# A recurrence loop on TensorE: 64x32 tiles instead of 64x64, outputs of two steps together, bodies of 8 steps

### Which function is being tuned?

```python
xz = jnp.einsum('bld,ed->ble', x, W_in)
x_inner, z = xz[..., :256], jax.nn.silu(xz[..., 256:])
A = -jnp.exp(A_log)
Bm = jnp.einsum('bld,nd->bln', x, W_B)
Cm = jnp.einsum('bld,nd->bln', x, W_C)
dt = jax.nn.softplus(jnp.einsum('bld,ed->ble', x, W_dt) + b_dt + dt_bias)
denom = 1.0 - dt[..., None] * A / 2.0
A_bar = (1.0 + dt[..., None] * A / 2.0) / denom
B_bar = dt[..., None] / denom

def step(state, inp):                       # 512 times
    A_t, Bb_t, B_t, x_t, C_t, c_t, s_t = inp
    state = A_t * state + Bb_t * B_t[:, None, :] * x_t[:, :, None]
    real, imag = state[..., :16], state[..., 16:]
    state = jnp.concatenate([real * c_t - imag * s_t, real * s_t + imag * c_t], axis=-1)
    return (state, jnp.einsum('bds,bs->bd', state, C_t))
...
```

### Which lines change?

- Every matmul of the scan has an output of 32 partitions instead of 64: eight tiles (2 rows of tiles by 4 columns of tiles) instead of four. There are twice as many instructions per step in `inputs`, `rotate` and `arguments`.
- The outputs of two steps (even, odd) go to different 32-column tiles at the same time, 128 channels at a time: 8 matmuls of 128 columns in each half of an odd step, in place of 4 of 256 columns.
- The groups of steps (`CH`) have 4 steps instead of 8, a body 8 instead of 16. GpSimd builds 4 steps at a time, the output banks are copied out every 8 steps, into two buffers, and ScalarE's queue issues the stores, four for 8 steps, in place of SyncE's two for 16.
- The inputs lie in device memory as blocks of 24 rows per step. Each term is stored twice, for even and odd steps apart: 24 stores of 128 KB for a batch in place of 6 of 256 KB. The inputs of a group of steps are then loaded by 4 transfers.
- The last body is no longer a special case: the loads, builds and arguments go on past step 512 inside the buffers.

```diff
-CH = 8
+CH = 4
 BODY = 2 * CH
...
-                    for c, part in enumerate((0, 1, 2, 0, 1, 0)):
-                        sp.dma_start(d["hdp"][1:, f % 2, c, bass.ds(h * 2 + f // 2, 1), :].rearrange("(q p) a e -> p (q a) e", p=P),
-                                     hparts[:, r, part, :].rearrange("p (q e) -> p q e", e=DI)).then_inc(stored, 16)
-
-                    sp.wait_ge(stored, (h * 4 + f) * 144 + 160)
+                    for term in range(2):
+                        for odd in range(2):
+                            place = h * 2 + f // 2 if odd != term else h + f // 2 * 2
+                            for c, part in enumerate((0, 1, 2, 0, 1, 0)):
+                                row = 12 * term + 6 * (f % 2) + c
+                                out = d["hdp"][1 - term:L + 1 - term, row, bass.ds(place, 1), :].rearrange("(q p o) a e -> o p (q a) e", p=P // 2, o=2)
+                                sp.dma_start(out[odd], hparts[odd::2, r, part, :].rearrange("p (q e) -> p q e", e=DI)).then_inc(stored, 16)
+
+                    sp.wait_ge(stored, (h * 4 + f) * 432 + 448)
                     sp.sem_inc(slot_free, 1)
...
-                    for term in range(2):
-                        lo = 64 * x + 12 * term
-                        steps = d["hdp"][bass.ds(u0 + term, CH)]
-                        sp.dma_start(mv[lo:lo + 12, slot, 0::2, :, :].rearrange("r u o e -> r u (o e)"),
-                                     steps[0::2, :, :, 2 * x:2 * x + 2, :].rearrange("u k c o e -> (k c) u (o e)")).then_inc(mv_loaded[slot], 16)
-                        for o in range(2):
-                            sp.dma_start(mv[lo:lo + 12, slot, 1::2, o, :],
-                                         steps[1::2, :, :, 2 * o + x, :].rearrange("u k c e -> (k c) u e")).then_inc(mv_loaded[slot], 16)
+                    sp.dma_start(mv[lo:lo + 24, slot, :, :, :].rearrange("r u o e -> r u (o e)"),
+                                 d["hdp"][bass.ds(u0, CH), :, 2 * x:2 * x + 2, :].rearrange("u r o e -> r u (o e)")).then_inc(mv_loaded[slot], 16)
...
             def rotate(i, j, half):
 
-                slot, v = j // 8 % 2, j % 8
+                slot, v = j // CH % 2, j % CH
                 cols = slice(half * P, (half + 1) * P)
-                for y in range(2):
-                    for x in range(2):
-                        ins = nc.tensor.matmul(q[64 * y:64 * y + 64, half, x, 0:P], rot[64 * x:64 * x + 64, slot, v, :],
-                                               aq[64 * x:64 * x + 64, j % 4, y, cols], start=False, stop=True)
+                for k in range(2):
+                    for y in range(2):
+                        for x in range(2):
+                            lo = 64 * y + 32 * k
+                            ins = nc.tensor.matmul(q[lo:lo + 32, half, x, 0:P], rot[64 * x:64 * x + 64, slot, v, 32 * k:32 * k + 32],
+                                                   aq[64 * x:64 * x + 64, j % 4, y, cols], start=False, stop=True)
                 ins.then_inc(q_ready, 1)
...
-                for y in range(2):
-                    for x in range(2):
-                        ins = nc.tensor.matmul(ys[64 * y:64 * y + 64, x, 0:DI], cy[64 * x:64 * x + 64, slot, y, 64 * v:64 * v + 64],
-                                               aq[64 * x:64 * x + 64, j % 4, y, :], start=j == 0, stop=j == BODY - 1)
+                for odd in range(2):
+                    for y in range(2):
+                        for x in range(2):
+                            lo, window = 64 * y + 32 * odd, 32 * (2 * w + odd)
+                            ins = nc.tensor.matmul(ys[lo:lo + 32, x, cols], cy[64 * x:64 * x + 64, slot, y, window:window + 32],
+                                                   aq[64 * x:64 * x + 64, (j + odd) % 4, y, cols], start=j == 0 and half == 0, stop=j == BODY - 2,
+                                                   skip_group_check=True)
...
+            def store(n, r, quarter):
+                y, odd = divmod(quarter, 2)
+                if quarter == 0:
+
+                    act.wait_ge(y_banks, n + 2)
+                    act.sem_inc(act_passed, 1)
+                steps = d["y"][bass.ds(n * BODY, BODY), :, y, :, :].rearrange("(v o) k x e -> o v k (x e)", o=2)
+                act.dma_start(steps[odd], yb[32 * quarter:32 * quarter + BODY, r, :, :].rearrange("r x e -> r (x e)")).then_inc(y_stored[r], 16)
+
+            def body(i, r, first=False):
+                for m in range(4):
+                    decay(i * 2 + r, m + 2)
+                    if not first:
+                        store(i * 2 + r - 1, 1 - r, m)
+                copy_out(i, r)
```

More of the change, by code:

```diff
@@ L41 @@
 EPS = 1e-5
-CH = 8
+CH = 4
 BODY = 2 * CH
 NB = L // BODY
-FILL = SLOTS1 // P // NB
+FILL = SLOTS1 // P // NT
 LN2 = float(np.log(2.0))
@@ L290, in phase_steps @@
         hparts = k.sb("hparts", [P, 2, 3, W], BF16)
-        zero = k.sb("zero", [P, DI], BF16)
+        zero = k.sb("zero", [12, 4 * DI], BF16)
         xs = k.sb("xs", [P, TQ, D])
@@ L493, in _ @@
         reduce(small, flat(s.sin_t[:, :, :]), TQ * HALF, 0)
-        reduce(angle_c[:, :], s.cos_c[:, :], L, 1)
-        reduce(angle_c[:, :], s.sin_c[:, :], L, 0)
+        reduce(angle_c[:, :], s.cos_c[:, 0:L], L, 1)
+        reduce(angle_c[:, :], s.sin_c[:, 0:L], L, 0)
         pool.sem_inc(angles_ready, 1)
         pool.wait_ge(sines_ready, 1)
-        step(g.tensor_scalar(s.sin_c[:, :], s.sin_c[:, :], sign_col[:, 0:1], None, ALU.mult))
+        step(g.tensor_scalar(s.sin_c[:, 0:L], s.sin_c[:, 0:L], sign_col[:, 0:1], None, ALU.mult))
     @block.scalar
@@ L506, in _ @@
         nc.scalar.activation(s.sin_t[:, :, :], s.sin_t[:, :, :], ACT.Sin)
-        nc.scalar.activation(s.cos_c[:, :], s.cos_c[:, :], ACT.Sin)
-        nc.scalar.activation(s.sin_c[:, :], s.sin_c[:, :], ACT.Sin).then_inc(sines_ready, 1)
+        nc.scalar.activation(s.cos_c[:, 0:L], s.cos_c[:, 0:L], ACT.Sin)
+        nc.scalar.activation(s.sin_c[:, 0:L], s.sin_c[:, 0:L], ACT.Sin).then_inc(sines_ready, 1)
 def phase_rotation(nc, d, s, ctx, block):
@@ L606, in _ @@
             for half in range(2):
-                ins = nc.vector.tensor_copy(s.c_col[:, half, odd::2], psT[:, half, odd::2])
+                ins = nc.vector.tensor_copy(s.c_col[:, half, odd:L:2], psT[:, half, odd::2])
             ins.then_inc(columns_read, 1)
@@ L644, in phase_scan @@
         mv, st, zeros = s.mv, s.st, s.zeros
-        rot = k.sb("rot", [P, 2, 8, 64])
-        tmp = k.sb("tmp", [P, 8, 64])
-        cy = k.sb("cy", [P, 2, 2, 8 * 66])
+        rot = k.sb("rot", [P, 2, CH, 64])
+        tmp = k.sb("tmp", [P, CH, 64])
+        cy = k.sb("cy", [P, 2, 2, CH // 2 * 66])
         a = k.sb("a", [P, RING_A, 2, DI])
         aq = k.sb("aq", [P, 4, 2, DI])
-        yb = k.sb("yb", [P, 2, DI])
+        yb = k.sb("yb", [P, 2, 2, DI])
         args = k.ps("args", [P, 2, 512])
@@ L667, in _, with load_args, load_inputs @@
             sp.dma_start(mask2[:, :], d["mask2"]).then_inc(loaded, 16)
-            def load(c, slot):
+            def load_args(c, slot):
+                sp.dma_start(s.marg[96:120, slot, :, :],
+                             d["lnp"][:, :, bass.ds(c * CH, CH), :].rearrange("c b u e -> (c b) u e")).then_inc(arg_loaded[slot], 16)
+            def load_inputs(c, slot):
                 u0 = c * CH
-                sp.dma_start(s.marg[96:120, slot, :, :],
-                             d["lnp"][:, :, bass.ds(u0, CH), :].rearrange("c b u e -> (c b) u e")).then_inc(arg_loaded[slot], 16)
@@ L674, in load @@
                 for x in range(2):
-                    sp.dma_start(st[64 * x:64 * x + 24, slot, :, :, :].rearrange("r u s n -> r u (s n)"),
+                    lo = 64 * x
+                    sp.dma_start(mv[lo:lo + 24, slot, :, :, :].rearrange("r u o e -> r u (o e)"),
+                                 d["hdp"][bass.ds(u0, CH), :, 2 * x:2 * x + 2, :].rearrange("u r o e -> r u (o e)")).then_inc(mv_loaded[slot], 16)
+                    sp.dma_start(st[lo:lo + 24, slot, :, :, :].rearrange("r u s n -> r u (s n)"),
@@ L686, in store @@
[L686 to L692 removed]
             for slot in range(2):
[L695 removed]
+                load_args(slot, slot)
+                load_inputs(slot, slot)
@@ L697, in _, with body @@
             wiped = d["rows1"].rearrange("(n p j) e -> n p j e", p=P, j=FILL)
-            sp.dma_start(wiped[0], zeros[:, :, :]).then_inc(filled, 16)
-            with sp.Fori(0, NB - 1) as i:
-                sp.dma_start(wiped[bass.ds(i + 1, 1)].rearrange("a p j e -> (a p) j e"), zeros[:, :, :]).then_inc(filled, 16)
+            def body(i):
                 for slot in range(2):
@@ L704, in _ @@
                     sp.wait_ge(arg_ready, (c + 1) * (CH // 2))
+                    sp.sem_inc(sp_passed, 1)
+                    load_args(c + 2, slot)
                     sp.wait_ge(mv_used, c + 1)
[L706 to L710, removed]
+                    sp.sem_inc(sp_passed, 1)
+                    load_inputs(c + 2, slot)
```

(122 more changed lines are left out.)

14 lines of the change are left out of this document (7 added, 7 removed).

### Where does the old version spend its time?

How to read it: one execution, slowest core, us unless ns; L and a number is a source line. 1 busy time by engine, 2 the same in 40 slices (tenths; PEclk the granted TensorE clock), 3 DMA queues, 4 the chain that set the end, 5 groups by cost and what they waited for, 6 DMA issues and landing times. The chain is left out here.

```text
span 2188.4 us, 69676 instructions
## 1 busy us (share of the span) xinstructions
PE 1356.3 (62%) x24537; PEld 985.2 (45%) x24538; DVE 1269.5 (58%) x2588; ACT 776.2 (35%) x1140; POOL 974.2 (45%) x1226
## 2 busy tenths in 40 slices
PE   4500015799999999999524344059999986774000
PEld 2200014577777777777423232025555546664000
DVE  5585535466666666666498588866666641221333
ACT  3553412344444444444311212015555552332000
POOL 4367843455545445555124122024444433443776
PEclk9755558899999999999855576559999997997555
DMA  2054446435445334444343152222222215996222
GB/s 57 21 179 126 114 124 194 92 92 103 94 98 101 92 99 100 95 102 95 97 143 96 32 173 92 82 68 81 79 79 79 78 42 166 287 307 206 61 66 61
DMA packets 247007, 238.13 MB, mean 109 GB/s; under 512 B 31727, under 2 KB 218541, under 8 KB 246953
## 3 DMA queue, kind: packets, MB, share of 16 engines
q1 hardware_dynamic: 211321, 171.40, 28.3%
q0 software_dynamic: 21808, 53.48, 10.0%
q10 hardware_dynamic: 13824, 12.59, 1.8%
HBM read 140.48 MB, written 99.91 MB: 110 GB/s over the span
## 5 line engine op out<-in xcount | busy, mean ns | idle before, releaser
L839 DVE TENSOR_TENSOR c_aq<-c_q,c_a 128x256 f32<-128x256 f32 x1024 | 434.2, 424 | 254.5 <-PE c_q L774 225.4
L774 PE MATMUL c_q<-c_aq,c_rot 64*64 64x128 f32 x8176 | 426.8, 271 | 3.1 <-issue 3.1
L853 ACT ACTIVATE c_a<-c_args,c_half_ln 128x1024 f32<-128x1024 f32 x256 | 285.1, 1114 | 356.0 <-PE c_args L726 356.0
L787 PE MATMUL c_ys<-c_aq,c_cy 64*64 64x256 f32 x4096 | 321.2, 378 | 1.4 <-issue 1.1
L1704 DVE TENSOR_REDUCE a_top<-a_psA 128x1 f32<-128x512 f32 (+3 forms) x352 | 216.7, 639 | 108.4 <-PE a_psA L1611 103.6
L1760 ACT ACTIVATE a_pt<-a_psB 128x512 f32<-128x512 f32 (+1 forms) x352 | 188.9, 562 | 232.2 <-PE a_psB L1625 231.6
L762 PE MATMUL c_q<-s_mv,s_st 64*64 64x128 bf16 x4096 | 256.9, 221 | 10.4 <-DMA s_mv<-hdp 2.8
L774 PEld LDWEIGHTS c_q<-c_aq,c_rot 64*64 64x64 f32 x8176 | 229.3, 134 | 42.4 <-issue 5.7
L719 PE MATMUL c_args<-s_alog,c_sel 64*64 64x512 bf16 x1024 | 208.5, 384 | 11.5 <-DMA s_marg<-lnp 5.8
L726 PE MATMUL c_args<-s_marg,c_sel 56*64 56x256 bf16 x2048 | 205.1, 277 | 0.0
L885 POOL TENSOR_TENSOR c_rot<-c_eye_j,s_cos_c 128x512 f32<-128x512 f32 x64 | 66.9, 1045 | 261.6 <-PE c_ys L787 259.9
(11 more groups left out here) (307 smaller groups left out, 2843.8 us busy)
## 6 DMA issues: line engine op xcount, KB each, us to landing
qk<-q_parts SPq DMA_DIRECT2D x48, 384.0 KB, 4.0
hdp<-t_hparts SPq DMA_DIRECT2D x48, 256.0 KB
s_st<-st SPq DMA_DIRECT2D x128, 96.0 KB
s_mv<-hdp SPq DMA_DIRECT2D x256, 48.0 KB
s_mv<-hdp SPq DMA_DIRECT2D x512, 24.0 KB
rows<-s_zeros SPq DMA_DIRECT2D x32, 384.0 KB, 2.4
x_x<-rows POOLq DMA_DIRECT2D x48, 256.0 KB, 5.9
x_w<-keys_values ACTq DMA_DIRECT2D x96, 128.0 KB, 3.8
```

The lines of the kernel that those rows point to most:

```text
L774: ins = nc.tensor.matmul(q[64 * y:64 * y + 64, half, x, 0:P], rot[64 * x:64 * x + 64, slot, v, :], aq[64 * x:64 * x + 64, j % 4, y, cols], ...
L787: ins = nc.tensor.matmul(ys[64 * y:64 * y + 64, x, 0:DI], cy[64 * x:64 * x + 64, slot, y, 64 * v:64 * v + 64], aq[64 * x:64 * x + 64, j % ...
L839: nc.vector.tensor_tensor(aq[:, j % 4, :, cols], q[:, half, :, 0:P], a[:, j % RING_A, :, cols], ALU.mult).then_inc(aq_ready, 1)
L853: ins = nc.scalar.activation(a[:, at:at + 2, :, :].rearrange("p u y e -> p u (y e)"), args[:, :, :], ACT.Tanh, bias=half_ln2[:, 0:1], scal ...
```

### How fast was the old version?

| What | Value |
|---|---|
| median of 3 runs | 2182.95 us |
| the profiled execution: its time, its span | 2190.02 us, 2188.4 us |
| PE busy over the span | 1356.3 us (62%), 24537 matmuls |
| PE weight loads busy | 985.2 us (45%), 24538 loads |
| VectorE busy | 1269.5 us (58%) |
| ScalarE busy | 776.2 us (35%) |
| GpSimd busy | 974.2 us (45%) |
| in 100 us of the recurrence (500 to 600 us) | PE 99.13 us with 2930 matmuls, VectorE 65.34 us, ScalarE 45.69 us, GpSimd 51.46 us |
| storing the inputs of the recurrence, 150 to 200 us | no matmul, VectorE 29.72 us, GpSimd 40.50 us, DMA 127 GB/s |

### What was predicted before the run?

The prediction took TensorE, 99.13 of 100 us busy, to set the recurrence's pace. 2183 - 87 (recurrence) + 15 (builds, copies and stores) + 25 (storing inputs) = 2136 us, range 2065 to 2225 us.

### Did it help?

The kernel now needs 4.0% more time.

The change makes the kernel slower: 2272.41 us, the median of 4 runs (2272.09 to 2273.88), against 2182.97 us before (4 runs). The ratio is 1.0405, with a 95% interval of 1.0385 to 1.0425. The span of the profiled execution is 2272.2 us.

The account below looks back on a forecast made before the run.

Parts of the forecast that it names:

- 512 x 0.17 = 87 us less: Recurrence: outputs of two steps on eight tiles save 212 ns a step; step falls from 1.30 to 1.13 us, 87 us less.
- the rival: Loads and matmuls cost a fixed time whatever their width: 18 ns for each of 76 pairs, 2259 us; slower: 0.20.
- I give both 15 us: GpSimd building four steps at a time, and ScalarE's copy out and stores coming twice as often, add 15 us together.
- 25 us: Storing inputs: 24 transfers a batch at 0.6 us, 16 us with the others, mostly hidden; last batch's tail and some batches add 25 us.
- The DMA share: While inputs are stored, DMA share of a batch period near 20 us would rise from 0.43 to about 0.65.

### Why was the prediction wrong?

The main cause of the measured slowdown is TensorE's instruction queue. With 64x32 tiles a step has 76 matmul records in place of 38, the array's work in each half step became short, and what the queue does between the matmuls (a register operation, a semaphore instruction, the loop's branch) is no longer hidden behind it. The loss lies at the borders of the groups and bodies, which the change made twice as many: what they add grew from 19 to 120 us, of which 22 us coincide with fetches of GpSimd and have no known cause. With one idle semaphore increment more in each half step the kernel with the change took 96 us more (94 ns for each of 1024), the kernel without it 47 us (46 ns each). With three quarters of the output columns left out in three of four pairs of steps, and the same instructions, it became only 11 us faster, of 61 that an array at its limit would have given.

**"512 x 0.17 = 87 us less" in the recurrence** was the step that failed. Measured are 59.7 us more: 738.5 us from first to last multiplication on VectorE in place of 678.8. In the steady part of the recurrence (600 to 900 us) a step takes 1.43 us in place of 1.30. The step took the streaming of the outputs off a step as if the array alone set the time. In the trace after, the half steps that cross no border take 0.62, 0.55, 0.62 and 0.60 us, 1.20 us a step, where 1.13 was forecast; before they took 0.58, 0.71, 0.53 and 0.71, 1.27 (medians from 600 to 900 us). So plain half steps gave about 512 x 0.07 = 36 us of the 87. In a part of them TensorE waits for VectorE's write, so that there the loop between the two engines holds the pace. And 8 steps take 11.43 us on average where 4 x 2.39 = 9.56 would be plain: 1.87 us on top, 64 times, 120 us. Before it was 20.83 us in 16 steps where 8 x 2.53 = 20.24 would be plain, 0.59 us, 32 times, 19 us. 36 us less and 101 more make 65 in the steady part; the whole recurrence is 59.7 us longer, because its first and last bodies, in which instructions are fetched, differ too. The sum had no term for TensorE's queue; only the rival had one, and it priced the number of matmuls, not what stands between them.

**The borders are the queue's own work, not waits for data.** From the loop's branch to the first load of the next body it is 0.74 us, with a register operation and a semaphore instruction twice in between, while VectorE had been done for about 0.6 us and GpSimd for longer. The records of TensorE's waits for loads, builds, arguments and output banks all stand at most 155 ns behind the record ahead of them, where 92 to 108 are the least. The wait for VectorE held the queue in 115 of 420 half steps, 96 of them in the middle of the groups; before the change it was 283 of 461. With wide tiles, and groups of 4 and bodies of 8 steps as in the change, the kernel took 2224.19 us, 48 us less than with narrow ones, and its recurrence was only 19.5 us longer than before the change. The borders are twice as many there too, and the array hides more of them: 16 steps take 21.78 us in place of 22.86 with narrow tiles and 20.83 before the change.

**Shorter bodies come with narrow tiles.** With the narrow tiles and bodies of 16 steps the kernel took 3033.38 us: the instruction queue's packets rose from 22 to 368 and TensorE stood over 3.6 us at a time. The prediction took the halved bodies as a separate choice.

**"I give both 15 us"** for GpSimd's builds and ScalarE's copies and stores: the mechanism isn't there. No wait of TensorE on GpSimd or ScalarE shows between 600 and 900 us. Doubling the groups does cost, but on TensorE's own queue. GpSimd's fetches do go with a loss of another kind: a body of 8 steps with two indirect DMAs takes 11.78 us, one without 11.08, 22 us in all, although TensorE waits for no semaphore of theirs. That the term comes near this number is luck.

**"25 us" for storing the inputs** was right in size: the recurrence starts 22.2 us later (14 to 28 us over all runs with this storage). The terms are less well met. A transfer took 0.80 us to issue and not the assumed 0.6, so 24 of them with the others take 21.7 us and not 16. A batch came every 24.8 us in place of 22.0, which adds 19 us over seven of them, where the forecast hid most of the batches. The DMA share was 0.63, forecast 0.65. That issuing on SyncE is the limit, and not the traffic, fits these numbers and was not tried.

**The rival of the prediction, a fixed cost of 18 ns for each pair of load and matmul (1.37 us a step, 2259 us), came nearest in time** but not in mechanism. In the trace equal loads follow each other by 3 to 7 ns at the median; the time goes into the instructions between the batches and into the borders, not evenly over the pairs.

What stays open is why TensorE's loads pause behind GpSimd's indirect DMAs: 70 pauses of 0.15 to 0.39 us in the middle of a row of rotation loads, 18.2 us in all, each 0.25 to 0.6 us behind the start of such a DMA and without an instruction fetch. Between 600 and 900 us the kernel before has none above 0.05 us among its rotation loads, and with wide tiles and the change's short groups the bodies with a fetch are longer by only 0.10 us in place of 0.7. A kernel without the fetches was not tried. Nor was one with fewer instructions between the same matmuls, or with the idle increment off the path between VectorE's signal and the rotation. Until then the share of the queue's throughput and that of the longer loop through VectorE are told apart by the trace's records alone.

### What carries over to other kernels?

Before splitting matmuls into more and narrower tiles, count what the engine's queue must do in the same time: the records, and above all the register operations, waits and branches between them. If the array is busy for 99% and the loads for 80%, a saving on the array is worth only the distance to the next limit, and one idle increment in the loop probes that distance: it cost 46 ns before the change already, half of the 94 ns after it. A loop body that no longer fits on the core, and a change of tile width inside the loop, can each cost more than the tiles save.

### What was not expected of the hardware?

- An idle semaphore increment on TensorE's queue cost 94 ns each on average in the kernel with narrow tiles, 46 ns in the one with wide tiles; two records of such instructions lie 150 ns apart, and a register operation and the semaphore instruction behind it 93 ns.
- Changing the tile width between 64x64 and 64x32 left 307 ns between the last load of one and the first of the other, where the same two loads lie 5 ns apart with narrow tiles alone and 83 ns with wide ones alone.
- A loop body of 16 steps with 152 matmul and load records a step made TensorE fetch instructions in every round and took 2.93 us a step in place of 1.44 (first to last multiplication); one of 8 steps did so only in its first rounds.
- Behind GpSimd's indirect DMAs TensorE's row of narrow loads paused for 0.15 to 0.39 us, and a body with two such DMAs took 0.7 us longer than one without. With wide tiles it was 0.10 us.
